# A fused decoder with fp32-accurate attention: high and low columns of v side by side in one stationary operand, with a new beginning, tail and order

**Profile.** How to read it: one execution, slowest core, us unless ns; L and a number is a source line. 1 busy time by engine, 2 the same in 40 slices (tenths; PEclk the granted TensorE clock), 3 DMA queues, 4 the chain that set the end, 5 groups by cost and what they waited for, 6 DMA issues and landing times.

```text
span 456.6 us, 9242 instructions; the slowest of 8 cores (453.5 to 456.6 us)
## 1 busy us (share of the span) xinstructions
PE 438.1 (96%) x3352; PEld 414.8 (91%) x3352; DVE 300.1 (66%) x698; ACT 283.1 (62%) x721; POOL 144.9 (32%) x171
## 2 busy tenths in 40 slices
PE   6889999999999999999999999999999999999991
PEld 6889999999898999999999999999989989899880
DVE  1488586556776787778798859877996644114217
ACT  3568667457566587777768767778697753322220
POOL 5352202000232634331350433504455256112002
PEclk9899999999999999999999999999999999999997
DMA  7824311700122263715570646035653350000001
GB/s 212 294 95 146 133 48 46 245 11 1 47 93 93 67 165 116 177 57 140 149 185 3 147 149 179 2 106 130 153 173 118 133 184 1 1 0 1 11 37 46
DMA packets 18028, 46.75 MB, mean 102 GB/s; under 512 B 2752, under 2 KB 3520, under 8 KB 17984
## 3 DMA queue, kind: packets, MB, share of 16 engines
q1 hardware_dynamic: 17984, 46.17, 34.7%
HBM read 32.53 MB, written 1.05 MB: 74 GB/s over the span
## 4 chain that ended last, share of the span: by engine, by line
PE 90%; DVE 3%; DMA 2%; ACT 1%; POOL 1%; issue 1%; SPq 0%; DVEq 0%; ACTq 0%
PE job L271 48%; PE out L271 15%; PE probsT L624 9%; PE scores L271 5%; PE probsT L271 5%; PE scores L749 3%; PE scores L727 3%; PE job L624 3%; DMA rows_sb<-in_acts 2%; ACT probs L883 1%; POOL rtmp L288 1%; ACT region L819 0%; DVE region L932 0%; DVE ntmp L284 0%; SPq L549 0%
## 5 line engine op out<-in xcount | busy, mean ns | idle before, releaser
L271 PE MATMUL job<-region,ring 128*128 128x256 f32 x960 | 127.4, 287 | 4.6 <-DVE region L935 2.5
L271 PEld LDWEIGHTS job<-region,ring 128*128 128x128 f32 x960 | 120.3, 193 | 6.6 <-issue 5.2
L271 PE MATMUL out<-pT_hi,region 128*128 128x256 f32 x384 | 85.9, 290 | 0.0
L935 POOL TENSOR_TENSOR ring<-stage,ring 128x1024 fp32r<-128x1024 f32 x26 | 62.1, 2396 | 66.6 <-ACT ring L821 66.6
L1117 DVE TENSOR_TENSOR pT_lo<-probsT,pT_hi 128x512 fp32r<-128x512 f32 x96 | 65.3, 688 | 25.6 <-ACT pT_hi L892 24.9
L892 ACT ACTIVATE pT_hi<-probsT 128x512 fp32r<-128x512 f32 x96 | 57.1, 603 | 34.2 <-PE probsT L624 22.6
L271 PEld LDWEIGHTS out<-pT_hi,region 128*128 128x128 f32 x384 | 65.3, 189 | 0.9
L883 ACT ACTIVATE probs<-scores,neg_max 128x256 f32<-128x256 f32 x128 | 59.7, 480 | 8.3 <-DVE neg_max L1104 7.9
L624 PE MATMUL probsT<-ident,probs 128*128 128x128 f32 x384 | 55.9, 272 | 0.0
L271 PE MATMUL out<-pT_lo,region 128*128 128x256 f32 x192 | 53.9, 281 | 0.0
L1104 DVE CUSTOM_DVE_ANT_0 scores<-scores,mask_add 128x256 f32<-128x256 f32 x128 | 51.4, 447 | 2.5 <-PE scores L749 2.5
(11 more groups left out here) (129 smaller groups left out, 717.1 us busy)
## 6 DMA issues: line engine op xcount, KB each, us to landing
stage<-in_w SPq DMA_DIRECT2D x47, 512.0 KB, 4.0
pack<-nat SPq DMA_DIRECT2D x96, 128.0 KB, 2.3
rows_sb<-in_rows SPq DMA_DIRECT2D x3, 768.0 KB, 8.4
stage<-in_acts SPq DMA_DIRECT2D x4, 512.0 KB, 6.2
rows_sb<-in_acts SPq DMA_DIRECT2D x2, 512.0 KB, 11.9
x<-in_x SPq DMA_DIRECT2D x2, 512.0 KB, 11.5
out<-x SPq DMA_DIRECT2D x4, 256.0 KB, 2.3
rows_sb<-in_w SPq DMA_DIRECT2D x1, 512.0 KB, 13.2
```

Source lines behind the costliest of these rows:

```text
L271: mm = pe.matmul(out, lhs[a], rhs[b], start=first and n == 0, stop=last and n == 2)
L935: ins = eng.tensor_tensor(lo, raw, hi, ALU.subtract)
```

**Timings so far.**

| what | value |
|---|---|
| median time | 458.16 us (457.88 to 459.11) |
| profiled execution, its own time | 458.43 us |
| span of the slowest core in it | 456.6 us |
| TensorE (PE) busy | 438.1 us, 96% of the span |
| VectorE (DVE) busy | 300.1 us, 66% |
| ScalarE (ACT) busy | 283.1 us, 62% |
| GpSimd (POOL) busy | 144.9 us, 32% |
| PE share of the chain that ended last | 90% |
| PE busy in 0 to 10, 10 to 20, 20 to 35 us | 6.92, 7.29, 13.70 us |
| PE busy in 35 to 280, 280 to 380, 380 to 445 us | 245.0, 98.85, 65.0 us |
| PE busy from 445 us on | 1.37 of the last 12 us |
| granted clock, 35 to 445 us | 1.00 |

**Task.**

```python
# block 0: 16 heads of 64
q = (x * rsqrt(mean(x**2)) * norm_w) @ wq;  k = ctx @ wk;  v = ctx @ wv
x = x + softmax(q @ k.T) @ v @ wo
# block 1: 16 heads of 32, d_model 512, d_ff 2048
x = layernorm(x + mha(x, x, mask_qk))        # self-attention ("sa")
x = layernorm(x + mha(x, ctx, mask_k))       # cross-attention ("ca")
x = layernorm(x + relu(x @ w1 + b1) @ w2 + b2)
```

**Patch.** The stationary operand of P.V for one head is one window of 128 columns. For a head whose output belongs in rows 0 to 63 it holds the high columns of v in the half that belongs to it and the low columns in the other half; for a head of rows 64 to 127 the halves are exchanged. A head is 4 matmuls (2 halves of the keys, each with the high and the low probabilities streamed) where there were 6, and low by low is computed too. Heads of either side accumulate in different columns of the bank (side 0 or side 1), and an item now uses both banks, one for each 128 output columns. The two row halves are added on the way out: ScalarE copies the low rows to SBUF (take_low, two instructions of 64 x 256) and VectorE adds them to the high rows (merge, two more), once for each half of the 16 items, so 32 times; these are the steps m in PLAN. The normalisation multiplies the sum in SBUF with the bank of transposed inverses; ScalarE's copy of that bank is gone.

With it, PLAN is reordered throughout; the first four pieces are split in halves, each released by itself; filler matmuls (f0 to f3) stand in the beginning; the order of the first loads differs; the zeroing of the first v windows is gone. At the end the last two steps of the second product of the feed-forward part finish tile 0 before tile 1 begins its last two steps, and the last layer norm goes tile by tile, with ScalarE's square root instead of the iteration.

```diff
...
+NSPLIT = 4
+FILL = 6
+FIRST_LOADS = "p0 p1 p2 p3 cols p4 x0 p5 p6 p7 x1"
 PLAN = """
-k0a +k0 *cT0 +q0 *xT0 *v0 k0b q0a sumsq0 q0b v0a *xT1 *k1 rms0 *cT1 v0b
...
+k0a rms0 f0 *cT0 *k0 f1 *q0 *xT0 k0b *v0 f2 q0a sumsq0 q0b f3 *xT1 v0a v0b
+s0 *cT1 q1a
+s1 rms1 *k1 e0 q1b e1 k1a sumsq1 k1b t0
+s2
+s3 *q1 v1a +v1 t1 e2 e3 v1b a0 t2 a1
 s4
...
+s57 m10.0 t53 e56 ln0.rsqrt a52 ln0.scale e57 t54 k12a k12b a53
+s58 t55 a54 t56 rep10 e58 inv10 ca0.0 ca0.1 a55 a56
+s59 t57
+s60 m10.1 e59 nv10 t58 e60 q12a
...
+y9 h12a h12b
 y10
-y11 h13a h13b ln4.scale
-y12 h14a h14b h15a h15b ln5.stats ln5.center
-y13 ln5.rsqrt
+y11 h13a h13b ln4.center
+y12 h14a
+y13 h14b h15a h15b ln4.rsqrt ln4.scale
...
-        def v_part(part, i):
+        def v_windows(i):
             layer = ITEMS[i][0]
-            wide = V_W[layer]
+            size = TB * V_W[layer]
             if layer == L0:
-                at = V_AT + (2 * (i % 2) + part) * TB * wide
+                at = V_AT + i % 2 * size
             else:
-                at = (V_AT if i % 2 else 2 * S_W) + part * TB * wide
-            return region[:, at:at + TB * wide].rearrange("p (t e) -> p t e", t=TB)
-
-        def v_columns(part, i):
-            d = HEAD[ITEMS[i][0]]
-            return v_part(part, i).rearrange("p t (n e) -> p t n e", e=d)[:, :, ::P // d, :]
+                at = V_AT if i % 2 else 2 * S_W
+            return region[:, at:at + size].rearrange("p (t w) -> p t w", t=TB)
+
+        def v_columns(part, i, side=None):
+
+            flat = v_windows(i).rearrange("p t (c w) -> p (t c) w", c=CU)
+            if HEAD[ITEMS[i][0]] == 64:
+                cols = flat.rearrange("p g (x e) -> p g x e", e=64)
+                return cols[:, :, 0:4:3] if part == 0 else cols[:, :, 1:3]
+            cols = flat.rearrange("p g (x e) -> p g x e", e=32)
+            if part == 0:
+                return cols[:, :, 0:16:5]
+            return cols[:, :, 2:8:5] if side == 0 else cols[:, :, 8:14:5]
...
                 i = item_of(g)
                 d = HEAD[ITEMS[i][0]]
                 j = g - G0[i]
+                c, r = divmod(j * d, P)
+                side = r // 64
                 if j == 0:
                     pe.wait_ge(s_job_done, JOB[("v", i)] + 1)
-                    wait_from(pe, s_o, i - 1)
+                if r == 0:
+                    wait_from(pe, s_merged, CU * (i - 1) + c + 1 if i else 0)
                 pe.wait_ge(s_pT_lo, g + 1)
-                c, r = divmod(j * d, P)
-                at = j * P - r
                 for kb in range(TB):
-                    mm = matmul3(pe, out_ps[i % 2][:, c * S:(c + 1) * S],
-                                 [v_part(part, i)[:, kb, at:at + P] for part in range(2)],
-                                 [s[:, g % 2, kb, :] for s in pT],
-                                 r == 0 and kb == 0, r == P - d and kb == TB - 1)
+                    for n in range(2):
+                        mm = pe.matmul(out_ps[c][:, side * S:(side + 1) * S], v_windows(i)[:, kb, j * P:(j + 1) * P],
+                                       pT[n][:, g % 2, kb, :], start=r % 64 == 0 and kb == 0 and n == 0,
+                                       stop=(r + d) % 64 == 0 and kb == TB - 1 and n == 1)
                 mm.then_inc(s_pv, 1)
...
+                if n == 2 * NG - 2:
+                    ffn_tile(n, 0)
+                elif n == 2 * NG - 1:
+                    ffn_tile(n, 0)
+                    for m in (n - 1, n):
+                        ffn_tile(m, 1)
...
+            def fill(n):
+
+                for _ in range(FILL):
+                    if n % 2:
+                        pe.matmul(out_ps[1][:, 0:P], ident[:, :].bitcast(F32R), ident[:, :].bitcast(F32R),
+                                  start=True, stop=True)
+                    else:
+                        transposes(out_ps[1], [ident[:, :]])
...
+        def both_sides(c):
+
+            for side in range(2):
+                here, there = slice(64 * side, 64 * side + 64), slice(64 - 64 * side, 128 - 64 * side)
+                yield here, out_ps[c][here, side * S:(side + 1) * S], out_ps[c][there, side * S:(side + 1) * S]
...
+            def take_low(i, c):
+                act.wait_ge(s_pv, (G0[i] * (1 - c) + G0[i + 1] * (1 + c)) // 2)
+                wait_from(act, s_merged, CU * (i - 1) + c + 1 if i else 0)
+                for here, _, low in both_sides(c):
+                    ins = act.activation(o_low[here, c, :], low, ACT.Copy)
+                ins.then_inc(s_low, 1)
...
-                    ins = act.activation(oT[0][:, :, :], two(out_ps[i % 2]), ACT.Copy)
+                    ins = act.activation(oT[0][:, :, :], o_sum[:, i % 2, :, :], ACT.Copy)
...
+            def last_roots(k):
+
+                act.activation(root[:, TB:TB + 1], ident[:, 0:1], ACT.Sqrt)
+                for t in range(TB):
+                    act.wait_ge(s_last, t * (LAST_OPS + 1) + 1)
+                    act.activation(root[:, t:t + 1], ve[:, t:t + 1], ACT.Sqrt, scale=-2.0).then_inc(s_sqrt, 1)
+                    if t == 0:
+                        act.wait_ge(s_last, LAST_OPS + 1)
+                        y = X[ln_batch(k)][:, 0, :]
+                        act.activation(y, y, ACT.Identity, bias=shift[:, 0:1], scale=rs[:, 0:1]).then_inc(s_normed, 1)
...
-            v_L0 = region[:, V_AT:V_AT + 4 * TB * V_W[L0]]
-            pool.memset(v_L0.bitcast(F32), 0.0).then_inc(s_zero, 1)
...
+            def finish_first_tile(k):
+
+                y = X[ln_batch(k)][:, 0, :]
                 wait_rows(pool, SA + k // 2)
-                pool.wait_ge(s_stats, k + TB)
-                pool.tensor_scalar(y, y, mv[:, 1, 0:1], None, ALU.subtract).then_inc(s_less_mean, 1)
-                pool.wait_ge(s_less_mean, 1)
-                pool.tensor_tensor(y, y, ln_row(k, 1), ALU.mult).then_inc(s_center, 1)
...
-                    ins = dve.tensor_tensor(out_ps[i % 2][:, :], out_ps[i % 2][:, :], inv_T[:, :], ALU.mult)
-                elif kind in ("q", "k"):
+                    dve.wait_ge(s_merged, CU * (i + 1))
+                    dve.wait_ge(s_job, n + 1)
+                    dve.wait_ge(s_job_done, n)
+                    dve.tensor_tensor(o_sum[:, i % 2, :, :], two(bank), o_sum[:, i % 2, :, :], ALU.mult).then_inc(s_job_done, 1)
+                    return
...
+            def merge(i, c):
+                dve.wait_ge(s_low, CU * i + c + 1)
+                wait_from(dve, s_o, i - 1)
+                for here, high, _ in both_sides(c):
+                    ins = dve.tensor_tensor(o_sum[here, i % 2, c, :], high, o_low[here, c, :], ALU.add)
+                ins.then_inc(s_merged, 1)
...
+            def last_norm(k):
+
+                wait_rows(dve, SA + k // 2)
+                dve.wait_ge(s_fin, TB * k)
+                for t in range(TB):
+                    y = X[ln_batch(k)][:, t, :]
+                    add_ffn(ln_batch(k), t)
+                    dve.bn_stats(stats[:, t, :], y).then_inc(s_bn, 1)
+                    dve.wait_ge(s_bn, TB * k + t + 1)
+                    dve.bn_aggr(mv[:, t, :], stats[:, t, :]).then_inc(s_stats, 1)
+                    dve.wait_ge(s_stats, k + t + 1)
+                    chain = chain_on(dve, s_last, t * (LAST_OPS + 1))
+                    v, r, h = ve[:, t:t + 1], rs[:, t:t + 1], ntmp[:, t:t + 1]
+                    chain(dve.tensor_scalar(v, mv[:, t, 1:2], LN_EPS, -0.5, ALU.add, ALU.mult))
+                    if t == TB - 1:
+                        dve.scalar_tensor_tensor(out=y, in0=y, scalar=mv[:, t, 0:1], in1=ln_row(k, 1),
+                                                 op0=ALU.subtract, op1=ALU.mult).then_inc(s_center, 1)
+                    dve.wait_ge(s_sqrt, t + 1)
+                    chain(dve.reciprocal(r, root[:, t:t + 1]))
+                    chain(dve.scalar_tensor_tensor(out=h, in0=r, scalar=r, in1=v, op0=ALU.mult, op1=ALU.mult))
+                    chain(dve.scalar_tensor_tensor(out=r, in0=h, scalar=1.5, in1=r, op0=ALU.add, op1=ALU.mult))
+                    if t == 0:
+                        dve.scalar_tensor_tensor(out=shift[:, 0:1], in0=mv[:, 0, 0:1], scalar=-1.0, in1=r,
+                                                 op0=ALU.mult, op1=ALU.mult).then_inc(s_last, 1)
+                dve.wait_ge(s_center, k + 1)
+                dve.scalar_tensor_tensor(out=y, in0=y, scalar=r, in1=ln_row(k, 2),
+                                         op0=ALU.mult, op1=ALU.add).then_inc(s_fin, 1)
...
+                if name in SPLIT:
+                    first = slice(0, PIECE // 2)
+                    eng.tensor_tensor(lo[:, first], raw[:, first], hi[:, first], ALU.subtract).then_inc(done, 1)
+                    eng.wait_ge(s_whi, hi_count(p, 1))
+                rest = slice(PIECE // 2 if name in SPLIT else 0, PIECE)
+                ins = eng.tensor_tensor(lo[:, rest], raw[:, rest], hi[:, rest], ALU.subtract)
...
```

(176 more changed lines are left out.)

236 lines of the change are left out of this document (84 added, 152 removed).

**After the run.** New time over old: 0.9652, so faster.

The changed kernel takes 442.6 us (median; undisturbed runs 442.46 to 442.65) against 458.5 us of the kernel before beside it: a ratio of 0.9652, interval 0.9635 to 0.9669, 15.9 us faster. The forecast was 432 us, 425 to 441. The direction was right and the size was not.

What follows compares the result with a forecast made beforehand. TensorE was taken to bound the kernel where P.V acts; 458.2 - 23.5 (matmuls) - 4.5 (tail) - 1.5 (beginning) + 3 (new waits) = 431.7 us, predicted as 432 us, between 425 and 441.

Steps and rivals of the forecast that it cites:

- matmuls: P.V: 192 of 576 matmuls go, all on the path, 22.8 to 24.4 us, taken as 23.5 us saved.
- tail: From last matmul (445.0 us) to store: 11.6 us becomes 6.5 to 7, tile 0 finishing early and a root; 4.5 us saved.
- beginning: First 35 us, 7 us of idle TensorE: half pieces and an earlier start of rms work save 1.5 us.
- new waits of TensorE: With less TensorE work to hide behind, some exp, transposition and low part chains and merges hold TensorE: 3 us allowed.
- TensorE sets the time: TensorE bounds the kernel at P.V: busy without a break 35 to 280 us, chain of waits 90% TensorE.
- The added copies and adds lie off the path: 64 ScalarE copies and 64 VectorE adds, at most 31 us on each engine, leave both still under TensorE.

**Why the forecast had the direction and missed the size.**

The forecast was 458.2 - 23.5 (matmuls) - 4.5 (tail) - 1.5 (beginning) + 3 (new waits of TensorE) = 431.7 us; the kernel took 442.6 us. Waits are counted here from the starts of TensorE's matmuls, on the median of the eight cores. Six settings were measured, each also by its trace; the first row is the kernel before, the last the changed one, and those with the new order and without copies and adds leave P.V's product out of the output (us):

| matmuls per head | order, banks, beginning and tail | copies and adds | waits | of them from 120 to 280 us | span |
|---|---|---|---|---|---|
| six | old | none | 15.7 | 5.9 | 455.5 |
| four | old | none | 22.8 | 11.1 | 440.4 |
| six | new | none | 19.2 | 6.3 | 454.4 |
| four | new | none | 21.9 | 9.4 | 435.2 |
| six | new | yes | 20.1 | 6.7 | 455.4 |
| four | new | yes | 25.2 | 10.9 | 438.6 |

- **TensorE sets the time, and fewer matmuls of P.V make it faster: right.** 192 matmuls of 128x256 went, and they are worth 22.2 us by the starts of matmuls, against 23.5 us forecast (22.8 to 24.4).
- **The waits of TensorE would grow by 3 us: this is the step that failed.** They grew by 9.5 us, from 15.7 to 25.2 us. The forecast named the mechanism (less TensorE work to hide behind) but worked out no number for it. The main cause is that the removed matmuls had been cover: they ran while ScalarE and VectorE worked through scores, exponential and low part of other heads. With two of the six matmuls of each head taken out of the old kernel, and no merge, new order or new tail, it took 444.5 us instead of 458.3: 13.7 us (15.1 by the median core) for 22.2 us of matmuls, and the waits rose by 7.1 us (15.7 to 22.8), 5.4 of them in waits over 0.15 us. The reverse agrees: two matmuls put back into each head of the changed kernel cost 15.6 us (16.7 by the median core), not 22 (458.1 us), and the waits fell by 5.1 us.
- **The added copies and adds lie off the path: only with the old cover.** Without them the changed kernel took 437.5 us, 5.1 us less (3.4 us by the median core's span, 3.3 us of it waits); with six matmuls per head they cost 1.5 us. Their busy time (51.3 us) stayed within the 62 us forecast as the most; their effect was put into the 3 us and was as large as these alone.
- **The order's share is not settled.** How the 9.5 us divide depends on the way through the table from its first row to its last. With the removal first, it adds 7.1 us, the new order gives 0.9 back and the merges add 3.3. With the order first, the order adds 3.5 us (1.2 of them by the new order of the last tiles, which the tail gives back), the removal 2.7 and the merges 3.3; with the merges put in before the removal, they add 0.9 and it adds 5.1. From 120 to 280 us, where the waits grew by 5.0 us, the removal is the largest term either way (5.2 or 3.1 us, the order -1.7 or 0.4, the merges 1.5). The new order was not tested apart from the new use of the banks, by which an item's first head waits for the merges of the item before. The changed kernel with the old list of steps and merges placed by hand took 490.2 us, and 32.6 of the 73.1 us of waits on its slowest core stand before the output projection, which needs the normalised output; it shows that the merges need an order made for them, not that this one costs nothing.
- **The tail would give 4.5 us: it gave 2.6.** The 11.6 us were counted from the end of tile 0's matmuls, 445.0 us, but matmuls went on to 446.4 us; from the last matmul's start it was 10.7 us, now 8.1. Tile 1's chain can't start before VectorE is through with tile 0 (433.3 us), and two of its operations take 1.03 us while GpSimd works on tile 0. Finishing tile 0 early brought a new wait of about 1.2 us: with the old tile order the kernel took 442.2 us, the same within the spread.
- **The beginning would give 1.5 us: the number is right, the reasons only in part.** The first scores stand at 20.6 us instead of 22.2. Of the reasons named, half pieces and an earlier start of the rms work, the second was not needed: the run with the old list of steps, which has neither it nor the fillers but keeps the half pieces and the new order of loads, had its first scores at 20.5 us. A third thing changed that the forecast did not name: before, the granted clock stood at its lower level for 3.4 us between 11 and 20 us on five of the eight cores, after on none (on two with the old list). What this was worth was not measured apart.

Together: of the 10.9 us between forecast and measurement, the waits are 6.5 us, the tail 1.9 and the matmuls 1.3, less 0.1 for the beginning. Another 0.9 us is the distance from the median core to the slowest, which grew from 1.2 to 2.0 us, and 0.3 us that the kernel before took 458.5 us and not 458.2 in this comparison.

Why 96% busy misled: before and after, the page gives TensorE 96%, and idle time of 0 us from 35 to 280 us before. The drawn length of a matmul, 0.28 us, hides waits up to 0.16 us; by the starts the count was 15.7 us already, though 13.9 us of it are short stalls whose cause no run shows. And the share is one of the whole span: on the slowest core TensorE's idle time from 35 to 430 us rose from 1.2 to 6.2 us even on the page, while that of the first 35 us fell from 7.1 to 3.7 us and the tail became shorter. The Trainium skill's page Perfetto Trace Analysis, section Identifying the Most-Contended Engine, says that busy time of matmuls does not tell how near a kernel is to its limit, and names in its place weight-load busy time and the share of the peak rate. The trace agrees on the first: the share stays 96% while the waits grow by 9.5 us. Weight-load busy time does not show them either: it goes only from 91% to 90%.

**What to carry to other kernels.**

The price of work removed from the engine that sets the time is an upper bound: this work can also be the cover of chains on other engines. Here 22 us of matmuls gave, by the median core, 15.1 us in the old order, 16.7 us with the merges and 19.2 us in the new order without them, with ScalarE and VectorE at 64 to 73% busy over the span. Try the removal alone first (it may leave work out), and where matmuls are pipelined, count waits from their starts. Try the new order alone as well: taken first it added 3.5 us of waits, taken last it gave 0.9 us back. Steps that lengthen the chain to the next product need an order made for them: 442.6 us with the new one and 490.2 us with the old one and untuned places for the merges.

**What was not expected of the hardware.**

The timeline of the end of the changed kernel (start us, us, engine), with tile 1's chain on VectorE and tile 0's last two steps on GpSimd:

```profile
432.70 0.22 DVE L1287 SCALAR_TENSOR_TENSOR ntmp<-rs,ve 128x1 f32<-128x1 f32 x1
...
434.29 1.26 POOL L1094 TENSOR_TENSOR x<-x,rows_sb 128x512 f32<-128x512 f32 x1 [34.83 <-ACT x L989]
...
435.07 1.03 DVE L1283 SCALAR_TENSOR_TENSOR x<-x,mv,rows_sb 128x512 f32<-128x512 f32 x1
435.63 1.59 POOL L1096 TENSOR_TENSOR x<-x,rows_sb 128x512 f32<-128x512 f32 x1
436.03 0.15 DVE L1286 RECIPROCAL rs<-root 128x1 f32<-128x1 f32 x1
436.21 1.03 DVE L1287 SCALAR_TENSOR_TENSOR ntmp<-rs,ve 128x1 f32<-128x1 f32 x1
```

The same VectorE operation on one column took 0.22 us alone and 1.03 us while GpSimd's 128x512 operation ran, and ended with it; the reciprocal, with one input, took 0.15 us beside GpSimd and 0.16 alone. The 1.03 us stand on each of the eight cores. Before, an operation of two columns took 1.20 us beside GpSimd against 0.16 alone. The Trainium skill's page SBUF — State Buffer, section SBUF: two separate sides, says that a VectorE instruction with two SBUF inputs and a GpSimd instruction that reads SBUF take a shared pair of ports as an exclusive lock, and that the later one waits until the other is through; the trace agrees, with about 0.8 us lost on tile 1's chain. The 128x512 operation at 435.07 us also took 1.03 us, where one of the same shape takes 0.75 us at the end (0.3 us more), and GpSimd's second operation took 1.59 us instead of 1.26.

Half the partitions saved no time here. VectorE's add of 64x256 took 421 ns; this is a subtraction of 128x256 in the same kernel, which also has one source in PSUM and one in SBUF:

```profile
L1163 DVE TENSOR_TENSOR region<-job,region 128x256 fp32r<-128x256 f32 x16 | 6.0, 418 | 3.9 <-ACT region L918 3.9
```

ScalarE's copy of 64x256 took 379 ns. No plain copy of 128x256 from PSUM is in this kernel; one of 128x512 took 599 ns, and copies of 128x512 and 128x1024 from SBUF 614 and 1062 ns, which is 0.875 ns for a column. An estimate from these three is 375 ns for 128x256. So a merge over all 128 rows at once would have cost what one row half costs here, as far as these rows tell; whether it can be laid out so was not tried.
